# Last decoder block: first scores in two half tiles, a tanh gate, and an earlier key projection

## The diff under test

The first scores of a step are made as two halves of two heads each, one ahead of the second scores and one behind them. Each half lies in its own half of the tile and has its own maximum on VectorE, and a half waits for the maximum before the last one, not for the last. On VectorE the normalisation of an earlier row tile now stands between the two maxima. The gate's sigmoid is made from tanh, as (1 + tanh(x/2))/2; the addition and the factor of a half are taken into VectorE's two operations behind it. The key projection of the next batch goes from the third unit of a period to the second, its move through DRAM from the fourth unit to the third, and the load of the context goes one unit ahead with them.

```diff
@@ -1905,10 +1905,10 @@
                 out += [("xp", p, j), ("xp", p, j + 1)]
             if u == 0 and j in (4, 5):
                 out += [("q", p, 0, j - 4)]
-            if u == 1 and j == 2:
-                out += [("q", p, 1, 0)]
-            if u == 2 and j < 3:
-                out += [(("q", p, 1, 1), ("kp", p), ("vp", p))[j]]
+            if u == 1 and j in (2, 7):
+                out += [("q", p, 1, 0) if j == 2 else ("kp", p)]
+            if u == 2 and j in (0, 2):
+                out += [(("q", p, 1, 1), ("vp", p))[j // 2]]
         return out
 
     HEAD = ([("xp", 0, i) for i in range(4)] + [("q", 0, c, n) for c in range(KC) for n in range(NC)]
@@ -2058,7 +2058,7 @@
                     load_stack(gg + 1)
                 if u == 3 and q + 2 < B:
                     load_xp(q + 2)
-                if u == 1 and q + 1 < B:
+                if u == 0 and q + 1 < B:
                     load_ctx(q + 1)
                 if u == 2 and 0 <= q - 1 < B:
                     load_xe(q - 1)
@@ -2071,9 +2071,8 @@
                     if u == 1:
                         store_parts(q + 1, 1, 0)
                     if u == 2:
+                        move_keys(q + 1)
                         store_parts(q + 1, 1, 1)
-                    if u == 3:
-                        move_keys(q + 1)
                 if u == 2 and 0 <= q - 2 < B:
                     for j in range(4):
                         store_out(q - 2, j)
@@ -2143,13 +2142,13 @@
                 gemm(ps[:, D:2 * D], lambda i: ctx1R[:, i, :, :].rearrange("p a b -> p (a b)"),
                      lambda i: wkv_x1[:, i, D:2 * D], KC).then_inc(c_full, 1)
 
-            def first_scores(gg, j):
+            def first_scores(gg, j, half):
                 b, g = gg // G, gg % G
-                if nf.n >= 1:
-                    pe.wait_ge(f_free, nf.n)
+                if nf.n >= 2:
+                    pe.wait_ge(f_free, nf.n - 1)
                 nf.up()
-                for h in range(4):
-                    at = (h // 2) * 512 + (h % 2) * KP
+                for a in range(2):
+                    h, at = 2 * half + a, half * 512 + a * KP
                     last = nc.tensor.matmul(psA[:, 0, at:at + KP], qst1[0:R1, gg % 4, h, j * P:(j + 1) * P],
                                             kst1[0:R1, b % 2, 4 * g + h, :], start=True, stop=True)
                 last.then_inc(f_full, 1)
@@ -2229,9 +2228,12 @@
                     pe.wait_ge(m1_loaded[gs % 2], 16 * (gs // 2 + 1))
                 for j in range(NT):
                     if gg < GROUPS:
-                        first_scores(gg, j)
+                        first_scores(gg, j, 0)
                     if 0 <= gs < GROUPS:
                         second_scores(gs, j // 4, j % 4)
+                    if gg < GROUPS:
+                        first_scores(gg, j, 1)
+                    if 0 <= gs < GROUPS:
                         if j % 4 == 3:
                             second_scores(gs, j // 4, 4)
                     if j == 1 and 1 <= gs <= GROUPS:
@@ -2335,7 +2337,7 @@
                 act.wait_ge(c_full, C_SLOT[key])
                 if at >= 2:
                     act.wait_ge(gvar_ready, at - 1)
-                nc.scalar.activation(rg[:, at % 2, :], c_tile(key)[:, 0:D], ACT.Sigmoid).then_inc(gate_made, 1)
+                nc.scalar.activation(rg[:, at % 2, :], c_tile(key)[:, 0:D], ACT.Tanh, scale=0.5).then_inc(gate_made, 1)
 
             for i in range(4):
                 copy_xp(0, i)
@@ -2441,7 +2443,7 @@
                             split_q(*key[1:])
                         if key[0] == "kp":
                             split_k(*key[1:])
-                    if j == 4 and u == 1 and q + 1 < B:
+                    if j == 6 and u == 0 and q + 1 < B:
                         spread_context(q + 1)
                     if j == 7 and 0 <= gg - 3 < GROUPS:
                         scale_values(gg - 3)
@@ -2474,13 +2476,12 @@
                     last = nc.vector.tensor_tensor(v1r[rows, b % 2, :, 32 * h:32 * h + HD], src, bia, ALU.add)
                 last.then_inc(c_dve, 1)
 
-            def maxima(gg, j):
-                if j == 0 and gg >= 2:
+            def maxima(gg, j, half):
+                if j == 0 and half == 0 and gg >= 2:
                     dve.wait_ge(c_full, C_SLOT[("mx", gg - 2)])
                 dve.wait_ge(f_full, nf.up())
-                nc.vector.tensor_reduce(out=negm1[:, gg % 2, :, j].rearrange("p (a b) -> p a b", a=2),
-                                        in_=psA[:, 0, :].rearrange("p (a n) -> p a n", a=2)[:, :, 0:2 * KP]
-                                        .rearrange("p a (b n) -> p a b n", b=2),
+                nc.vector.tensor_reduce(out=negm1[:, gg % 2, 2 * half:2 * half + 2, j],
+                                        in_=psA[:, 0, half * 512:half * 512 + 2 * KP].rearrange("p (a n) -> p a n", a=2),
                                         axis=AX_X, op=ALU.max, negate=True).then_inc(f_free, 1)
 
             def split_max(gg):
@@ -2524,9 +2525,11 @@
                 key, at = ("rv", b, j), NT * b + j
                 dve.wait_ge(c_full, C_SLOT[key])
                 dve.wait_ge(gate_made, at + 1)
-                nc.vector.tensor_tensor(rg[:, at % 2, :], c_tile(key)[:, D:2 * D], rg[:, at % 2, :], ALU.mult).then_inc(c_dve, 1)
+                nc.vector.scalar_tensor_tensor(out=rg[:, at % 2, :], in0=rg[:, at % 2, :], scalar=1.0, in1=c_tile(key)[:, D:2 * D],
+                                               op0=ALU.add, op1=ALU.mult).then_inc(c_dve, 1)
                 dve.wait_ge(c_dve, C_FREED[key])
-                link(nc.vector.tensor_tensor(XE[:, b % 2, j, :], XE[:, b % 2, j, :], rg[:, at % 2, :], ALU.add))
+                link(nc.vector.scalar_tensor_tensor(out=XE[:, b % 2, j, :], in0=rg[:, at % 2, :], scalar=0.5,
+                                                    in1=XE[:, b % 2, j, :], op0=ALU.mult, op1=ALU.add))
                 link(nc.vector.bn_stats(bst3[:, 1, :], XE[:, b % 2, j, :]))
                 nc.vector.bn_aggr(mv3[:, 2 + j % 2, :], bst3[:, 1, :]).then_inc(gvar_ready, 1)
 
@@ -2550,12 +2553,14 @@
                     if key and key[0] == "rv":
                         gated(*key[1:])
                     if gg < GROUPS:
-                        maxima(gg, j)
+                        maxima(gg, j, 0)
                     key = step_back(gg, j, 2)
                     if key and key[0] == "o":
                         normalise_x(*key[1:])
                     if key and key[0] == "rv":
                         normalise_out(*key[1:])
+                    if gg < GROUPS:
+                        maxima(gg, j, 1)
                     if u == 0 and 0 <= q - 2 < B and j in (5, 6):
                         mix(q - 2, j - 5, (xk, xr)[j - 5])
                     if u == 2 and j == 3 and q + 1 < B:
```

## What the kernel has to compute

```python
def _L1_xattn_ref(q, kv, key_padding_mask, Wq, bq, Wkv, bkv, Wo, bo):
    Q = (q @ Wq + bq).reshape(Bc, Tq, H, HD).transpose(0, 2, 1, 3)
    KV = (kv @ Wkv + bkv).reshape(Bc, Tk, 2, H, HD).transpose(2, 0, 3, 1, 4)
    K, V = (KV[0], KV[1])
    attn = jnp.einsum('bhqd,bhkd->bhqk', Q, K) * scale
    attn = jnp.where(key_padding_mask[:, None, None, :], -jnp.inf, attn)
    attn = jax.nn.softmax(attn, axis=-1)
    out = jnp.einsum('bhqk,bhkd->bhqd', attn, V)
    return out.transpose(0, 2, 1, 3).reshape(Bc, Tq, Dm) @ Wo + bo

def _L1_ffn_ref(x, W_r, W_k, W_v, mu_r, mu_k):
    xr = mu_r * x + (1.0 - mu_r) * x_prev      # x_prev: x shifted by one row
    xk = mu_k * x + (1.0 - mu_k) * x_prev
    r = jax.nn.sigmoid(jnp.einsum('btc,dc->btd', xr, W_r))
    k_act = jnp.square(jax.nn.relu(jnp.einsum('btc,dc->btd', xk, W_k)))
    return r * jnp.einsum('btc,dc->btd', k_act, W_v)

x = _layernorm(x + _L1_xattn_ref(x, ctx_1024, mask, ...), axis=-1)
x = _layernorm(x + _L1_ffn_ref(x, ...), axis=-1)
```

## The kernel as it stood

| | |
|---|---|
| time, median of 3 runs | 2646.59 us (2644.69 to 2653.12) |
| the profiled execution's own time | 2647.83 us |
| its span in the profile | 2646.0 us |
| TensorE matmuls (PE) busy | 2120.5 us, 80% |
| weight loads (PEld) busy | 1193.6 us, 45% |
| VectorE (DVE) busy | 1460.5 us, 55% |
| ScalarE (ACT) busy | 1243.4 us, 47% |
| GpSimd (POOL) busy | 674.2 us, 25% |

### One profiled run, no edit

One profiled execution on the slowest core, in us unless ns is written; L12 is line 12 of the kernel. 1 busy time (PEld: TensorE's weight loads), 2 busy tenths in 40 slices (PEclk: granted clock), 3 DMA queues, 4 the chain that ended last, 5 costly groups with the idle time before them and its releaser, 6 DMA issues. The chain is left out here.

```text
span 2646.0 us, 32547 instructions
## 1 busy us (share of the span) xinstructions
PE 2120.5 (80%) x11571; PEld 1193.6 (45%) x11586; DVE 1460.5 (55%) x2643; ACT 1243.4 (47%) x2672; POOL 674.2 (25%) x750
## 2 busy tenths in 40 slices
PE   3688888888888689999999533989899756787786
PEld 1234344344342455565555412556566532444444
DVE  3545366366563276766667368476662233556555
ACT  1154544544535265555555173757522223374662
POOL 4610320220010100000000257464340231432222
PEclk7799999999999899999999756999999967898898
DMA  6422433432321100000000100000000254533311
GB/s 162 120 58 67 88 70 72 84 74 57 67 49 37 59 19 7 19 15 19 17 7 11 62 26 0 27 16 25 11 27 13 89 98 97 117 84 85 68 52 41
DMA packets 127859, 139.78 MB, mean 53 GB/s; under 512 B 35933, under 2 KB 102369, under 8 KB 127602
## 3 DMA queue, kind: packets, MB, share of 16 engines
q1 hardware_dynamic: 127698, 137.69, 22.5%
HBM read 99.16 MB, written 38.47 MB: 52 GB/s over the span
## 5 line engine op out<-in xcount | busy, mean ns | idle before, releaser
L512 ACT ACTIVATE pbuf_sb<-psB 128x512 f32<-128x512 f32 (+1 forms) x608 | 330.7, 573 | 323.2 <-PE psB L394 300.5
L679 DVE TENSOR_REDUCE negm_sb<-psA 128x1 f32<-128x768 f32 (+6 forms) x352 | 346.9, 1022 | 159.1 <-PE psA L382 156.6
L1036 ACT ACTIVATE pw_sb<-psA,nmx_sb 128x154 f32<-128x154 f32 x512 | 192.0, 387 | 194.4 <-DVE nmx_sb L1127 194.4
L391 PE MATMUL psB<-qst_sb,kst_sb 99*128 99x512 bf16 (+3 forms) x768 | 232.3, 332 | 42.9 <-ACT pbuf_sb L512 34.7
L380 PE MATMUL psA<-kst_sb,qst_sb 96*128 96x512 bf16 (+3 forms) x768 | 198.2, 337 | 28.5 <-DVE negm_sb L679 25.4
L1127 DVE TENSOR_REDUCE nmx_sb<-psA 128x4 f32<-128x616 f32 x128 | 102.3, 799 | 176.4 <-PE psA L904 176.4
L408 PE MATMUL psO<-pbuf_sb,V_sb 128*32 128x512 f32 (+3 forms) x1536 | 168.0, 510 | 8.7 <-ACT OT_sb L498 7.4
L2481 DVE TENSOR_REDUCE negm_sb<-psA 128x4 f32<-128x640 f32 x128 | 104.0, 812 | 126.8 <-PE psA L2153 126.7
L2308 ACT ACTIVATE pb_sb<-psB 128x512 f32<-128x512 f32 x160 | 92.2, 598 | 150.3 <-PE psB L2163 149.9
L391 PEld LDWEIGHTS psB<-qst_sb,kst_sb 99*128 99x128 bf16 x768 | 74.3, 98 | 179.7 <-ACT pbuf_sb L512 146.3
L1076 POOL TENSOR_SCALAR std_sb<-mv_sb 128x1 f32<-128x1 f32 x32 | 7.3, 228 | 503.4 <-DVE mv_sb L1154 503.4
(11 more groups left out here) (267 smaller groups left out, 4550.1 us busy)
## 6 DMA issues: line engine op xcount, KB each, us to landing
qst_sb<-parts_dram SPq DMA_DIRECT2D x192, 128.0 KB, 4.4
rden_sb<-dens_dram SPq DMA_DIRECT2D x128, 128.0 KB, 2.7
parts_dram<-parts_sb SPq DMA_DIRECT2D x32, 384.0 KB, 2.5
kst_sb<-parts_dram SPq DMA_DIRECT2D x96, 128.0 KB, 7.1
x_dram<-X_sb SPq DMA_DIRECT2D x64, 128.0 KB, 1.7
parts_dram<-partsb_sb SPq DMA_DIRECT2D x16, 384.0 KB, 2.8
xT_sb<-xT SPq DMA_DIRECT2D x4, 1024.0 KB, 5.4
X_sb<-x SPq DMA_DIRECT2D x4, 1024.0 KB, 5.3
```

The costliest lines, as they stand in the source:

```text
L391: last = nc.tensor.matmul(psB[:, k, at:at + hi - lo], kst[0:MAX_ROWS, gg % 3, h, i * P:(i + 1) * P], qst[0:MAX_ROWS, gg % 3, h, lo:hi], st ...
L512: nc.scalar.activation(pbuf[:, key % 2, heads[0]:heads[-1] + 1, lo:hi], psB[:, (nb.n - 1) % 2, 0:len(heads) * (hi - lo)] .rearrange("p (h ...
L679: nc.vector.tensor_reduce(out=negm[:, gg % 2, heads[0]:heads[-1] + 1, j], in_=psA[:, (na.n - 1) % 2, :].rearrange("p (h n) -> p h n", h=le ...
L1036: last = nc.scalar.activation(pw[:, m % 2, h, :], psA[:, m % 2, at:at + K], ACT.Exp, bias=nmx[:, m % 2, h:h + 1], accum_out=psx[:, m % 3, ...
```

## On the chip

The kernel now needs 1.4% less time.

The changed kernel took 2612.5 us (median of 4 runs, 2600.97 to 2618.61) against 2645.64 us of the kernel before in the same runs. The ratio is 0.9859, with a 95% interval of 0.9826 to 0.9893: about 37 us less by the ratio; the two medians differ by 33 us. The profiled execution took 2618.61 us and is the slowest of the four; its span is 2616.6 us.

The account below looks back on a forecast made before the run. TensorE was taken to set the pace in the last block, so only its waiting could be won. Gains of 17 + 30 + 10 = 57 us gave 2589 us, range 2558 to 2620.

Parts of the forecast that it names:

- the half tiles: TensorE's waits on the maxima in the last block: two halves in turn and shorter gates take back 30 of 53.1 us.
- the keys: At three period starts the trip through DRAM holds first scores 20.0 us; moved a unit ahead, it gives back 17 us.
- table loads: ScalarE's switches between gate and exponential: with tanh sharing exp's table, 10 us come back in the last units with gates.
- The way to slower: Second maximum behind normalisation: if VectorE's order sets pace, extra reduces and delays cost 58 us, giving 2677 us; slower 0.04.

## Review

### Why the prediction was right in direction and range, and too high by the half tiles

The forecast was 2589 us, within 2558 to 2620, as the sum of three gains: 17 us from the keys, 30 us from the half tiles and shorter gates, 10 us from table loads in the last units. The time came out at 2612.5 us, a ratio of 0.9859 (0.9826 to 0.9893), about 37 us of the 57 forecast. The kernel is faster, clear of noise, as forecast with a chance of 0.92; but the gain is 1.4%, and under a bar of 2% it counts as no change, which had been given 0.04.

That the time fell inside the range owes something to luck: the range admits gains from 27 to 89 us, and the misses had opposite signs. The largest of the three terms gave about a third of its forecast and the table loads in the last units half, while the keys gave some 6 us more than theirs.

In what follows a unit is the work on one group of four heads of one batch, and four units make a period. On TensorE each ends with a transpose of the row maxima; unit n runs from the n-th of these to the next.

**Main cause.** What made the kernel faster is above all the keys' earlier projection and trip through DRAM. With that part alone the kernel took a ratio of 0.9914 (0.9884 to 0.9944) of the time before, 22.8 us less, out of some 37. Before, TensorE stood still for 20.0 us in three period starts until the keys had come back from DRAM; after, that wait is gone, and the three units concerned are 20.4 us shorter together.

**The keys, 17 us forecast.** Right, if anything low: the wait came back whole. The granted clock rose as well. With the keys alone moved, units 4, 8 and 12, which open a period, are 21.0 us shorter in the trace; their granted clock went from 0.72, 0.88 and 0.86 of full speed to 0.92, 1.00 and 0.92, and TensorE's busy time in them from 57.6 to 53.4 us. No run separates the clock from the wait. The cost of the move is small: the splitting of the keys on GpSimd now falls among the gates, and in unit 10 it stands, with the scaling of the attention's output, ahead of the deviation that a normalisation waits for. The kernel after, around 2345 us:

```profile
2341.49 0.79 POOL L2402 TENSOR_TENSOR k_sb<-k_sb,kparts_sb 128x320 f32<-128x320 f32 x1 [3.26 <-ACT kparts_sb L2304]
...
2343.63 2.34 POOL L2409 TENSOR_TENSOR OT_sb<-OT_sb,rden_sb 128x1024 f32<-128x1024 f32 x1
...
2346.24 0.57 POOL L2419 TENSOR_TENSOR rstd_sb<-std_sb,mhalf_sb 128x1 f32<-128x1 f32 x1
...
2346.85 1.23 DVE L2538 TENSOR_SCALAR XE_sb<-XE_sb,mv_sb,rstd_sb 128x256 f32<-128x256 f32 x1 [3.51 <-POOL rstd_sb L2419]
...
2348.54 0.45 PE L2152 MATMUL psA<-kst_sb,qst_sb 97*128 97x160 bf16 x2 [4.61 <-DVE negm_sb L2483]
```

VectorE waits 3.51 us for that deviation, and TensorE 4.61 us for the maximum behind it. With the keys alone moved VectorE waits 3.72 us there; before, it has no such wait in this unit.

**The table loads, 10 us forecast for the last units.** Right in kind, twice too high. Adding tanh to the moved keys took the ratio from 0.9914 to 0.9887, about 7 us, with the intervals overlapping; in the traces the part behind the last transpose, which has no first scores, shortens by 4.6 us and the stretch from the first transpose to the last by 3.0 us. All 41 loads of 1283 ns went, 52.6 us of ScalarE. Nine of them stood in the last part; the other 32 stood in the four units with gates, 9, 10, 13 and 14, which shorten by 5.8 us together while other units lengthen. That stretch belongs to the 30 us of the forecast, which included the shorter gates. The kernel before, around 2553 us:

```profile
2552.46 1.28 ACT L2338 ACT_TABLE_LOAD   x1
2553.76 0.38 ACT L2338 ACTIVATE rg_sb<-psA 128x256 f32<-128x256 f32 x1
2554.16 1.28 ACT L2308 ACT_TABLE_LOAD   x1
2555.45 0.60 ACT L2308 ACTIVATE pb_sb<-psB 128x512 f32<-128x512 f32 x1
```

The Trainium skill (ScalarE: Activation LUTs, Table sets: the hidden batching unit) puts tanh in the set of exp, and the trace agrees: of the 41 loads between the two none is left. The Trainium skill (ScalarE: Activation LUTs, What ACT_TABLE_LOAD costs) puts a switch at some 2.66 us with a drain; here the next instruction starts 1.30 us after the load does, and the measurement decides.

**The half tiles, 30 us forecast: the term that was mis-sized.** With the half tiles alone the kernel took a ratio of 0.9979 (0.9961 to 0.9998), 5.5 us less, and on top of keys and tanh they make up about 7 us (0.9887 to 0.9859, intervals overlapping); with the 3.0 us of the gates above, some 10 of the 30 us came. The step that failed was to take 30 of the 53.1 us of waits on the maxima as time that a second buffer and shorter gates give back. Only half a step ahead can be held in it, and the traces show three things that bear on the rest; no run takes one of the three away.

First, many steps had no wait to give. In the output units, 7, 11 and 15, a step of TensorE is full of the output projection. With the keys moved, the gate by tanh and one tile of scores, around 2495 us, and after the whole change, around 2487 us, the steps look like this:

```profile
2494.56 0.44 PE L2152 MATMUL psA<-kst_sb,qst_sb 97*128 97x160 bf16 x4
2494.84 0.38 PE L2162 MATMUL psB<-qst_sb,kst_sb 100*128 100x512 bf16 x1
2495.06 1.89 PE L2104 MATMUL psA<-wo_x_sb,OT_sb 128*128 128x256 f32 x8
2496.79 0.44 PE L2152 MATMUL psA<-kst_sb,qst_sb 97*128 97x160 bf16 x4
```

```profile
2486.78 0.30 PE L2152 MATMUL psA<-kst_sb,qst_sb 97*128 97x160 bf16 x2
2486.92 0.38 PE L2162 MATMUL psB<-qst_sb,kst_sb 100*128 100x512 bf16 x1
2487.14 0.30 PE L2152 MATMUL psA<-kst_sb,qst_sb 97*128 97x160 bf16 x2
2487.28 1.93 PE L2104 MATMUL psA<-wo_x_sb,OT_sb 128*128 128x256 f32 x8
2489.04 0.30 PE L2152 MATMUL psA<-kst_sb,qst_sb 97*128 97x160 bf16 x2
```

From one step's first scores to the next it is 2.23 us with one tile and 2.26 us with two halves. As a whole these three units grew with the halves: from 85.9 to 93.8 us with the half tiles alone, where the transpose at the end of each waits 1.6 to 1.7 us for the last maximum and waited for none before, and from 86.1 to 90.8 us on top of keys and tanh. With the half tiles alone the other twelve units fell from 285.7 to 276.0 us, 3.8 us of it in the wait on the keys, so most of what the halves brought there was lost here.

Second, the longest waits stand behind VectorE's other work, and both halves with them. The longest of all, after the change, is at 2203 us:

```profile
2202.60 0.35 DVE L2501 RECIPROCAL dens_sb<-dens_sb 128x32 f32<-128x32 f32 x1 [8.59 <-DMA dens_sb<-dens_dram]
2202.88 0.82 DVE L2483 TENSOR_REDUCE negm_sb<-psA 128x2 f32<-128x320 f32 x2
2202.99 0.33 SPq L2018 DMA_DIRECT2D dens_dram<-dens_sb  x1
2203.36 0.45 PE L2152 MATMUL psA<-kst_sb,qst_sb 97*128 97x160 bf16 x2 [7.38 <-DVE negm_sb L2483]
```

VectorE stands 8.59 us at the reciprocals until the denominators have come back from DRAM, with finished score tiles behind it. Before, the same place read:

```profile
2204.35 0.35 DVE L2500 RECIPROCAL dens_sb<-dens_sb 128x32 f32<-128x32 f32 x1 [5.62 <-DMA dens_sb<-dens_dram]
...
2205.44 0.71 PE L2153 MATMUL psA<-kst_sb,qst_sb 97*128 97x160 bf16 x4 [4.90 <-DVE negm_sb L2481]
```

TensorE reached it earlier and waited longer: units 1 and 2 are 4.3 us shorter, unit 3 is 1.2 us longer. That a part of the gain is given back there is read from the traces; no kernel with the reciprocals moved was tried. Moving both maxima ahead of VectorE's gate and residual left 43.0 us of waits on the maxima of 48.8 us, so that part of the order is not what holds most of them; its ratio, 0.9828 (0.979 to 0.9866), can't be told from that of the change. In the traces this order does shorten the four units with gates, with halves from 109.4 to 98.6 us and with one tile from 109.1 to 97.7 us. The ratios show 8 and 2 us of it, within the noise. With this order the halves stand about 13 us below one tile, again with overlapping intervals.

Third, TensorE's own time grew where its waits fell. Its waits on the maxima between the first and the last transpose, and that stretch as a whole (length, then busy time of TensorE, weight loads, VectorE, ScalarE and GpSimd, granted clock, DMA share and GB/s), with one tile (keys moved, tanh):

```profile
PE psA L2152 <- DVE negm_sb L2480: 50.2, 43, 4.6
PE psA L2210 <- DVE negm_sb L2480: 7.8, 9, 1.9
2163.60:2511.00 347.40, 278.26 (x1493) 159.63 (x1494) 208.40 (x387) 139.68 (x252) 117.17 (x140) 0.90 0.44 98
```

and after:

```profile
PE psA L2152 <- DVE negm_sb L2483: 37.4, 41, 7.4
PE psA L2210 <- DVE negm_sb L2483: 11.4, 8, 3.3
2156.90:2505.20 348.30, 284.58 (x1494) 155.18 (x1494) 211.46 (x508) 139.58 (x252) 120.91 (x143) 0.89 0.45 98
```

The waits fall by 9.2 us, TensorE's busy time rises by 6.3 us, and the stretch does not shorten. The granted clock may be a part of it: from 0.90 to 0.89, some 3 us by an estimate from these two rows. But the half tiles alone show 281.0 to 287.8 us busy with the clock at 0.87 both times. The group of the first scores' 512 matmuls grew from 63.6 to 83.9 us though each takes 252 ns as before: in the steps above four in a row take 0.44 us and each pair 0.30 us. Matmul ends are modelled in the profile, so how much of this is real is not settled.

**The way to slower** named the place of the second maximum behind a normalisation as the danger, at 2677 us. Such waits are there but small. They show at the transposes that end a unit; after, around 2445 us:

```profile
2444.54 2.34 POOL L2409 TENSOR_TENSOR OT_sb<-OT_sb,rden_sb 128x1024 f32<-128x1024 f32 x1 [1.07 <-DMA rden_sb<-dens_dram]
...
2445.20 1.83 DVE L2538 TENSOR_SCALAR XE_sb<-XE_sb,mv_sb,rstd_sb 128x256 f32<-128x256 f32 x1
...
2446.95 0.48 DVE L2483 TENSOR_REDUCE negm_sb<-psA 128x2 f32<-128x320 f32 x1
...
2447.48 0.40 PE L2210 MATMUL psA<-ident_sb,negm_sb 128*32 128x128 f32 x1 [3.34 <-DVE negm_sb L2483]
```

With both maxima put ahead of the normalisation the ratio was 0.9858 (0.9831 to 0.9885), the same as the change, and in its trace the transposes waited 2.8 us less in sum.

### What to carry to other kernels

A wait of the bounding engine on a transfer that can be issued earlier can be worth its full length, if what it moves past does not stand on the path: 20.0 us of wait gave 22.8 us here (15 to 31 by the interval). A wait on another engine need not be worth its length: look at what that engine did before it released. The second buffer here did not hide the transfer that stood ahead of the reduce in VectorE's order, and in the traces the units that had no wait to give grew longer. Removed table loads do not count by their sum: 52.6 us of loads gave about 7 us.

### What the runs showed of the hardware beyond what was expected

Operations of VectorE took several times their length while GpSimd worked on a large tile. After the change a normalisation of 128x256 took 1.83 us beside a GpSimd multiplication of 2.34 us, against 0.41 us at 2442.64 us in the same trace, and a residual addition of 128x256 took 4.58 us at 2361.46 us beside a GpSimd addition of 4.53 us, against 0.42 us. A reduce of half the elements took 480 ns against 812 ns, 59% of the whole. Switching ScalarE's table took 1.28 us, and the activation started 0.02 us behind the load's end.
